# Plain attention of a five-stage image network: tiles 0, 2 and 5 of each image weighed in single precision

## The chip, the cores and the metric

The kernel runs on all eight cores of one Trainium2 chip. Every core computes four of the 32 images with the same program and exchanges nothing with the others. The metric is the device time of the slowest core in microseconds (us). TensorE's clock has two levels in the rows here, 2.4 GHz (granted clock 1.0) and 1.2 GHz (0.5).

## The reference, cut to what matters

`x` is 32 images of 32 x 32 pixels with 64 channels. It goes through a windowed attention block with its feed-forward layer, a gated pair layer, then as 1024 tokens per image through plain attention, an expert layer in which each expert chooses tokens, an attention with projections, and a routed expert layer. The change touches the plain attention alone:

```python
def _L2_attn_ref(seq):
    attn = jnp.einsum('blc,bmc->blm', seq, seq)
    attn = jax.nn.softmax(attn, axis=2)
    out = jnp.einsum('blm,bmc->blc', attn, seq)
    return out
...
t = _to_tokens(x)
t = t + _L2_attn_ref(_ln_t(t))
```

## The kernel before

**The stage.** `stage_attend` (lines 923 to 1161) runs the plain attention of images 0 to 3 of a core, one after the other. An image has 1024 tokens, which are cut into eight tiles of 128 (`NT` = 8). The scores are symmetric, so one block of scores (128 tokens of tile m by all 1024 tokens) serves as the transposed block that the weighing needs.

- `score n m` (TensorE, lines 1119 and 1120): four half-precision matmuls of 512 columns give the 128 x 1024 scores of tile m of image n, in one of two pairs of PSUM banks.
- `exp n m` (ScalarE, line 1063): the exponentials, from PSUM into a single-precision tile. Tile 0 goes into a buffer of its own, `a2_whole`; tiles 1 to 7 go into a ring of four, `a2_ex`.
- `high n m`: the exponentials rounded to half precision (`a2_exh`). ScalarE makes five of an image (tiles 1, 3, 4, 6 and 7, line 1070), VectorE two (tiles 2 and 5, line 1037).
- `low n m` (VectorE, line 1030): what the rounding left, single-precision tile minus high half, as half precision (`a2_exl`).
- `weigh n m` (TensorE): for each of eight groups of 128 output tokens, exponentials (stationary) times the normed tokens of tile m with a column of ones (moving, 65 columns). For tiles 1 to 7 that is three half-precision matmuls per group (lines 1152, 1153, 1155: high by high, high by low, low by high). For tile 0 it is one single-precision matmul per group, straight from `a2_whole` (line 1131); the profile shows each of these as two records. `weigh n 0` does seven of the groups; the eighth, which shares its bank with the other image's sums, is done at the start of `weigh n 1`.
- `sums n` (VectorE, lines 1021 to 1025): divides by the column of sums and adds to the tokens.

**Around it.** `near` and `far` are the parts of the layer norm that precede an image's attention (`far` 0, 2, 3, 6: sum and centring, square and sum of squares, the power on GpSimd at line 103, the multiplication on GpSimd at line 110; `near` 2 and 4: cut into halves, turn, copy). The last steps of the gated pair layer of image 3 (`blocks: last 3 ...`, `gate 3 ...`) run beside image 0 of the attention; the expert layer (`pool`) of images 0 and 1 runs beside images 2 and 3; the attention with projections (`qkv`) comes after.

**What sets the order.** Each engine works through a hand-written list of steps, `ORDER` (lines 2071 to 2435), strictly in that order; semaphores make one engine wait for another. The lists for this stage, cut to the steps that the prediction follows:

```
"tensor": attend: score 1 0, score 1 1, weigh 0 0, ..., weigh 0 7
          attend: score 1 2, score 1 3, score 1 4, score 1 5, score 1 6, near 2 4, weigh 1 0, weigh 1 1, score 1 7, weigh 1 2
          attend: weigh 1 3, weigh 1 4, score 2 0, score 2 1, weigh 1 5, weigh 1 6, score 2 2, score 2 3, score 2 4, score 2 5
          attend: score 2 6, weigh 1 7, weigh 2 0, weigh 2 1, weigh 2 2
          pool: norm_turn 0
          attend: near 3 4, score 2 7, weigh 2 3, weigh 2 4, weigh 2 5, weigh 2 6, score 3 0, score 3 1, weigh 2 7
          pool: norm_turn 1, logits 0 0, logits 0 1
          attend: weigh 3 0, weigh 3 1, score 3 2, ..., score 3 6, weigh 3 2
          pool: turn 0 / attend: score 3 7, weigh 3 3 / pool: gather 0
          attend: weigh 3 4, weigh 3 5, weigh 3 6, weigh 3 7
"scalar": exp 1 0, exp 1 1, high 1 1, last 3 0, near 2 2, exp 1 2, exp 1 3, exp 1 4, high 1 3, high 1 4, exp 1 5, ...
"gpsimd": far 2 3, far 2 6, near 2 2, last 3 1, last 3 2, last 3 3, constants, far 3 3, far 3 6, norm_sumsq 0, ...
```

Of the kernel before, what the change touches and what calls it, by code (L numbers as in the profile page):

```python
# [7 lines left out]
ALU = mybir.AluOpType  # L8
# [5 lines left out]
P = 128  # L14
# [908 lines left out]
def stage_attend(net, d):  # L923

    nc, sem = net.nc, net.sem
    RING, PARTS = 4, 8
    WHOLE = 0
    VECTOR_HIGH = (2, 5)
# [9 lines left out]
    exl = sb("a2_exl", [P, PARTS, TOK], F16)  # L938
# [25 lines left out]
    def low_count(at):  # L964

        i, h, m = at
        return (NT - 1) * (2 * i + h) + m

    def high_count(at):

        i, h, m = at
        before = len([k for k in VECTOR_HIGH if k <= m])
        if m in VECTOR_HIGH:
            return high_v, len(VECTOR_HIGH) * (2 * i + h) + before
        return high_s, (NT - 1 - len(VECTOR_HIGH)) * (2 * i + h) + m - before

    def exps(at):

        return whole[:] if at[2] == WHOLE else ex[:, at[2] % RING]

# [17 lines left out]
    def vector(dve):  # L998
        def near(image, k):
            i, h, _ = tile_of(image, k)  # L1000
            n, w = base + image, wk[h]
            if k == 4:
                take_turned(nc, ln, n + 1, w, ps_t)

        def far(image, k):
            i, h, _ = tile_of(image, k)
            n, w, src = base + image, wk[h], tv[:, i, h]
            if k == 0:
                dve.wait_ge(net.t_ready["t"], 2 * i + h + 1)

                dve.wait_ge(net.norms[h]["normed"], B)
                norm_sum(nc, ln, n + 1, src, w)
                norm_centre(nc, ln, n + 1, src, w)
            if k == 2:
                norm_sumsq(nc, ln, n + 1, w)

        def sums(n):
            at = tile_of(n, NT - 1)
            i, h, _ = at
            dve.wait_ge(weighed, count(at))  # L1020
            nc.vector.reciprocal(rinv[h][:], outs[h][:, :, C]).then_inc(inverted, 1)
            dve.wait_ge(inverted, n + 1)
            nc.vector.tensor_tensor(o[h][:], outs[h][:, :, 0:C], spread(rinv[h][:], C), ALU.mult).then_inc(normed, 1)
            dve.wait_ge(normed, n + 1)
            nc.vector.tensor_tensor(tv[:, i, h], tv[:, i, h], o[h][:], ALU.add).then_inc(added, 1)

        def low_part(n, k):
            at = tile_of(n, k)
            dve.wait_ge(*high_count(at))
            nc.vector.tensor_tensor(exl[:, k], exps(at), exh[:, k], ALU.subtract).then_inc(low, 1)  # L1030

        def high_part(n, k):
            at = tile_of(n, k)
            dve.wait_ge(exped, count(at))
            if past(at, PARTS):
                dve.wait_ge(weighed, count(at, PARTS))
            nc.vector.tensor_copy(exh[:, k], exps(at)).then_inc(high_v, 1)

        return {"near": near, "far": far, "sums": sums, "low": low_part, "high": high_part}

    def scalar(act):
        def near(image, k):
            i, h, _ = tile_of(image, k)
            n, w = base + image, wk[h]
            if k == 2:
                if 2 * i + h >= 2:
                    act.wait_ge(weighed, NT * (2 * i + h - 1))
                cut_high(nc, ln, n + 1, w, w["xn"], high=C)

        def far(image, k):  # L1050
            i, h, _ = tile_of(image, k)
            if k == 2:
                norm_square(nc, ln, base + 2 * i + h + 1, wk[h])

        def exp(n, m):
            at = tile_of(n, m)
            act.wait_ge(scored, count(at))
            if m == WHOLE:
                if past(at, NT - 1):
                    act.wait_ge(weighed, count(at, NT - 1))  # L1060
            elif past(at, RING) and m - RING != WHOLE:
                act.wait_ge(low, low_count(tile_at(at[0], at[1], m - RING)))
            nc.scalar.activation(exps(at), ps_s[:, m % 2], ACT.Exp, bias=shift[:]).then_inc(exped, 1)  # L1063

        def high_part(n, k):
            at = tile_of(n, k)
            act.wait_ge(exped, count(at))
            if past(at, PARTS):
                act.wait_ge(weighed, count(at, PARTS))
            nc.scalar.activation(exh[:, k], exps(at), ACT.Copy).then_inc(high_s, 1)  # L1070

        return {"near": near, "far": far, "exp": exp, "high": high_part}

    def gpsimd(pool):
# [6 lines left out]
        def far(image, k):  # L1081
# [11 lines left out]
    def tensor(pe):  # L1093
# [29 lines left out]
        def weigh(n, k):  # L1123
            ia, ha, _ = at = tile_of(n, k)
            if k == WHOLE:
# [4 lines left out]
            def weigh_whole(g):  # L1130
                return nc.tensor.matmul(outs[ha][:, g], whole[:, P * g:P * g + P], xn1[ha][:, WHOLE],
                                        start=g in FRESH[ha], stop=False, skip_group_check=True)

            if k == WHOLE:
# [3 lines left out]
                for g in range(NT):  # L1138
                    if g != SHARED[ha]:
                        ins = weigh_whole(g)  # L1140
                ins.then_inc(weighed, 1)
                return
            if k == WHOLE + 1:
                if past(at, NT):
                    pe.wait_ge(normed, 2 * ia + ha)
                weigh_whole(SHARED[ha])
            for g in range(NT):
                out = outs[ha][:, g]
                e_high = exh[:, k, P * g:P * g + P]
                e_low = exl[:, k, P * g:P * g + P]  # L1150
# [667 lines left out]
def stage_route(net, d):  # L1818
# [217 lines left out]
    def tensor(pe):  # L2036
# [65 lines left out]
        attend: score 1 0, score 1 1, weigh 0 0, weigh 0 1, weigh 0 2, weigh 0 3, weigh 0 4, weigh 0 5, weigh 0 6, weigh 0 7  # L2102
        attend: score 1 2, score 1 3, score 1 4, score 1 5, score 1 6, near 2 4, weigh 1 0, weigh 1 1, score 1 7, weigh 1 2
        attend: weigh 1 3, weigh 1 4, score 2 0, score 2 1, weigh 1 5, weigh 1 6, score 2 2, score 2 3, score 2 4, score 2 5
        attend: score 2 6, weigh 1 7, weigh 2 0, weigh 2 1, weigh 2 2
# [96 lines left out]
        attend: far 2 2, high 0 5, low 0 5, low 0 6  # L2202
# [12 lines left out]
        pool: max 0, norm_sum 2, prob 0, top 0
        attend: high 3 2
        pool: rest 0
        attend: low 3 2
        pool: mask 0
        attend: low 3 3, high 3 5  # L2220
        pool: turn 0
        attend: low 3 4, low 3 5, low 3 6, low 3 7
# [156 lines left out]
        qkv: score 1 2, score 1 3, cut 1 2, cut 1 3, proj 2 0, score 1 4, cut 1 4, proj 2 1, score 1 5, cut 1 5, norm 3 1  # L2379
        qkv: proj 2 2, score 1 6, cut 1 6, proj 2 3, score 1 7, cut 1 7  # L2380
# [7 lines left out]
        qkv: score 2 7, cut 2 7, score 3 0, score 3 1, cut 3 0, cut 3 1, proj 3 4, score 3 2, score 3 3, cut 3 2, cut 3 3  # L2388
# [23 lines left out]
        qkv: cut 0 7, cut 1 0, norm 2 2, norm 2 3, norm 2 4, cut 1 1, cut 1 2, cut 1 3  # L2412
        qkv: cut 1 4, cut 1 5, cut 1 6, cut 1 7, norm 3 2, norm 3 3, cut 2 0, norm 3 4, cut 2 1
# [233 lines left out]
```

## Time and profile before

| what | value |
|---|---|
| time, median of 3 runs | 426.05 us (424.08 to 427.23) |
| the profiled execution's own time | 429.87 us |
| its span (core 1, the slowest) | 427.7 us |
| spans of the eight cores | 417.1 to 427.7 us |
| busy on core 1 | TensorE 311.1, VectorE 335.4, ScalarE 285.4, GpSimd 245.0 us |

The rows of this document show core 1 unless they say otherwise; times in them count from the start of that core's span. PE is TensorE's matmuls, PEld its weight loads, DVE VectorE, ACT ScalarE, POOL GpSimd. The profiled execution took 2.2 us more than its span, and 3.8 us more than the median of the runs.

### The profile page before, as it was taken

Reading aid. Unit: us, or ns where it says so; the run is one execution under the profiler, and the core shown is the slowest. Engines: PE = TensorE matmul, PEld = TensorE weight load, DVE = VectorE, ACT = ScalarE, POOL = GpSimd, SP = SyncE. Lnnn points to the kernel's source line nnn. Section 1 sums busy time; section 2 is a strip of 40 time slices with the busy share of each in tenths; the row PEclk is TensorE's granted clock in tenths of the full one; section 3 lists DMA queues with packets and bytes.
Section 4 is the critical chain, followed back from the end, with each engine's and each line's share of the span. In section 5 each row is a group of like instructions: output and inputs, shape, how many; then the busy total and the mean of one; then the engine's idle time right before and its main releaser. Section 6 shows DMA issues by size and latency. Waiting matters only on the chain.

```text
span 427.7 us, 10485 instructions; the slowest of 8 cores (417.1 to 427.7 us)
## 1 busy us (share of the span) xinstructions
PE 311.1 (73%) x4328; PEld 215.8 (50%) x4328; DVE 335.4 (78%) x601; ACT 285.4 (67%) x479; POOL 245.0 (57%) x189
## 2 busy tenths in 40 slices
PE   0447698697684758799858864769978998977661
PEld 0323455364562625377545563338867766974210
DVE  3579756868638569879977998797799998778893
ACT  1354658958547279759774942645959778885994
POOL 8445223162745953659970023314578688986796
PEclk9999969889858799899998995689999999999997
DMA  8824323210010011101010010000100000000011
GB/s 169 174 53 103 94 62 97 54 51 2 8 46 1 2 26 25 43 10 26 2 27 2 1 28 14 12 12 3 28 14 14 2 8 10 4 2 2 0 51 49
DMA packets 8649, 14.16 MB, mean 33 GB/s; under 512 B 2516, under 2 KB 3865, under 8 KB 8602
## 3 DMA queue, kind: packets, MB, share of 16 engines
q1 hardware_dynamic: 6008, 8.09, 7.6%
q10 hardware_dynamic: 2594, 5.41, 5.0%
q8 instruction: 34, 0.56, 0.6%
q14 instruction: 13, 0.11, 0.1%
HBM read 7.33 MB, written 1.05 MB: 20 GB/s over the span
## 4 chain that ended last, share of the span: by engine, by line
PE 32%; DVE 28%; ACT 16%; POOL 9%; issue 6%; DMA 3%; SPq 2%; ACTq 1%; POOLq 0%; DVEq 0%
ACT f_mixed_s L2002 5%; DVE a_nmax L1623 5%; DVE a_exl L1030 4%; POOL work_rstd L103 3%; POOL work_hl L124 2%; DVE work_xc L84 2%; PE banks L1760 2%; DMA su_fc<-in_fc_dram 2%; DVE work_xT L149 2%; DVE work_sum L78 2%; PE banks L138 2%; PE banks L826 2%; PE banks L1787 2%; PE banks L1789 2%; ACT bl_gel L656 2%
## 5 line engine op out<-in xcount | busy, mean ns | idle before, releaser
L103 POOL TENSOR_TENSOR work_rstd<-work_ss,nhalf 128x8 f32<-128x8 f32 x28 | 51.0, 1823 | 71.9 <-DVE work_ss L97 71.9
L1695 POOL TENSOR_TENSOR a_prl<-a_pr,a_prh 128x896 f16<-128x896 f32 x32 | 61.2, 1930 | 33.0 <-ACT a_prh L1675 32.9
L1623 DVE TENSOR_REDUCE a_nmax<-banks 128x1 f16<-128x1024 f32 x32 | 39.1, 1223 | 4.5 <-PE banks L1760 3.8
L1670 ACT ACTIVATE a_pr<-banks 128x1024 f32<-128x1024 f32 x32 | 32.2, 1019 | 13.7 <-PE banks L1789 12.7
L1030 DVE TENSOR_TENSOR a_exl<-a_ex,a_exh 128x1024 f16<-128x1024 f32 x28 | 36.8, 1338 | 3.1 <-ACT a_exh L1070 3.1
L124 POOL TENSOR_TENSOR work_hl<-work_xn,work_hl 128x504 f16<-128x504 f32 (+1 forms) x18 | 20.9, 1159 | 23.6 <-ACT work_hl L116 23.6
L1787 PE MATMUL banks<-a_qx,a_kh 128*128 128x128 f16 x256 | 31.9, 222 | 2.1 <-DVE a_qm L1627 2.1
L1789 PE MATMUL banks<-a_qm,a_kl 128*128 128x128 f16 x256 | 31.9, 222 | 0.0
L1063 ACT ACTIVATE a_ex<-banks,shift 128x1024 f32<-128x1024 f32 x28 | 30.3, 1107 | 1.2 <-PE banks L1120 0.9
L1675 ACT ACTIVATE a_prh<-a_pr 128x896 f16<-128x896 f32 x32 | 29.6, 948 | 0.5
L91 ACT ACTIVATE work_sq<-work_xc 128x512 f32<-128x512 f32 x28 | 17.6, 627 | 17.8 <-DVE work_xc L84 17.7
L1119 PE MATMUL banks<-work_xT 128*128 128x512 f16 x64 | 26.1, 409 | 4.1 <-ACT a_ex L1063 4.1
L138 PE MATMUL banks<-half_consts,work_hl 128*128 128x128 f16 x224 | 20.4, 247 | 11.3 <-POOL work_hl L124 8.3
L1787 PEld LDWEIGHTS banks<-a_qx,a_kh 128*128 128x128 f16 x256 | 25.3, 100 | 5.7 <-DVE a_qm L1627 4.4
L2002 ACT ACTIVATE f_mixed_s<-banks,f_gates 128x64 f32<-128x64 f32 x128 | 27.0, 500 | 0.9 <-PE banks L362 0.9
L1789 PEld LDWEIGHTS banks<-a_qm,a_kl 128*128 128x128 f16 x256 | 25.5, 100 | 1.1
L1120 PE MATMUL banks<-work_xT,a_xTb 128*128 128x512 f16 x64 | 26.0, 406 | 0.0
L138 PEld LDWEIGHTS banks<-half_consts,work_hl 128*128 128x128 f16 x224 | 16.2, 111 | 17.9 <-issue 11.8
L1152 PE MATMUL banks<-work_hl,a_exh 128*128 128x65 f16 x224 | 22.6, 196 | 3.2 <-DVE a_exl L1030 3.2
L110 POOL TENSOR_TENSOR work_xn<-work_xc,work_rstd 128x512 f32<-128x512 f32 x22 | 23.7, 1077 | 1.6
L1807 PE MATMUL banks<-a_vl,a_prh 128*128 128x65 f16 x224 | 24.0, 192 | 0.0
L1806 PE MATMUL banks<-a_vh,a_prh 128*128 128x65 f16 x224 | 24.0, 195 | 0.0
(270 smaller groups left out, 1167.8 us busy)
## 6 DMA issues: line engine op xcount, KB each, us to landing
staged<-in_experts_dram ACTq DMA_DIRECT2D x8, 256.0 KB, 3.9
staged<-in_experts_dram ACTq DMA_DIRECT2D x4, 512.0 KB, 3.6
bl_km<-qk_high SPq DMA_DIRECT2D x32, 32.0 KB, 2.0
a_xTb<-work_xT SPq DMA_DIRECT2D x8, 128.0 KB, 2.3
out_dram<-tokens SPq DMA_DIRECT2D x4, 256.0 KB, 2.1
bl_qg<-qk_high SPq DMA_DIRECT2D x12, 64.0 KB, 2.0
tokens<-in_x_dram SPq DMA_DIRECT2D x2, 256.0 KB, 6.8
tokens<-in_x_dram ACTq DMA_DIRECT2D x2, 256.0 KB, 10.3
```

Source lines behind the costliest of these rows:

```text
L103: nc.gpsimd.tensor_tensor(w["rstd"], w["ss"], nhalf, ALU.pow).then_inc(ln["rstd"], 1)
L124: engine.tensor_tensor(w["hl"][:, :, low:low + n], x[:, :, 0:n], w["hl"][:, :, high:high + n], ALU.subtract).then_inc(ln["pair"], 1)
L138: last = nc.tensor.transpose(bank[:, g * P:(g + 1) * P], w["hl"][:, g, 0:2 * C], ident16)
L1030: nc.vector.tensor_tensor(exl[:, k], exps(at), exh[:, k], ALU.subtract).then_inc(low, 1)
L1063: nc.scalar.activation(exps(at), ps_s[:, m % 2], ACT.Exp, bias=shift[:]).then_inc(exped, 1)
L1623: nc.vector.tensor_reduce(nmax[:, g, C:C + 1], ps_a, AX.X, ALU.max, negate=True).then_inc(maxed, 1)
L1670: nc.scalar.activation(pr[:, g % RING], ps_s[:, g % 2], ACT.Exp).then_inc(exped, 1)
L1675: nc.scalar.activation(prh[:, g % RING], pr[:, g % RING, 0:P * SPLIT], ACT.Copy).then_inc(high, 1)
L1695: nc.gpsimd.tensor_tensor(prl[:, r], pr[:, r, 0:P * SPLIT], prh[:, r], ALU.subtract).then_inc(low, 1)
L1787: nc.tensor.matmul(out, kh[h][:, keys], qx[h][:, queries], start=True, stop=False, skip_group_check=True)
L1789: last = nc.tensor.matmul(out, kl[h][:, keys], qm[h][:, queries], start=False, stop=True, skip_group_check=True)
L2002: ins = nc.scalar.activation(mixed_s[:, h, e, g // 2], ps_e[:, g % BANKS, C * e:C * e + C], ACT.Identity, scale=gates[q][h][:, g, e:e + 1])
```

## The change

Tiles 2 and 5 of each image are weighed as tile 0 was: by eight single-precision matmuls (two records each) from the exponentials themselves. Their high halves (both on VectorE) and low halves are no longer made. The ring of exponentials has eight tiles and holds tile 0 too (`a2_whole` is gone); the buffers of halves have five tiles instead of eight. An exponential now waits for the tile that held its place, the same tile of the image before: for its weighing if that was one of 0, 2, 5, else for its low half. GpSimd's multiplication `far n 6` waits for weighing 5 (before: 1) of the image two earlier, since the normed tokens are now read until then. In the lists of steps only VectorE's changes, by the sixteen steps that are gone; those of the other engines hold the same steps in the same order, wrapped differently.

```diff
-    RING, PARTS = 4, 8
-    WHOLE = 0
-    VECTOR_HIGH = (2, 5)
+    RING, PARTS = 8, NT
+    WHOLE = (0, 2, 5)
+    VECTOR_HIGH = ()
+    SPLIT = [m for m in range(NT) if m not in WHOLE]
...
-    exh = sb("a2_exh", [P, PARTS, TOK], F16)
-    whole = sb("a2_whole", [P, TOK], F32)
+    exh = sb("a2_exh", [P, len(SPLIT), TOK], F16)
...
     def exps(at):
-        return whole[:] if at[2] == WHOLE else ex[:, at[2] % RING]
+        return ex[:, (NT * (2 * at[0] + at[1]) + at[2]) % RING]
...
         def exp(n, m):
             at = tile_of(n, m)
             act.wait_ge(scored, count(at))
-            if m == WHOLE:
-                if past(at, NT - 1):
-                    act.wait_ge(weighed, count(at, NT - 1))
-            elif past(at, RING) and m - RING != WHOLE:
-                act.wait_ge(low, low_count(tile_at(at[0], at[1], m - RING)))
+            if past(at, RING):
+                held = tile_at(at[0], at[1], m - RING)
+                if held[2] in WHOLE:
+                    act.wait_ge(weighed, count(held) + (held[2] == 0))
+                else:
+                    act.wait_ge(low, low_count(held))
...
-                    pool.wait_ge(weighed, NT * (2 * i + h - 2) + WHOLE + 2)
+                    pool.wait_ge(weighed, NT * (2 * i + h - 2) + max(max(WHOLE) + 1, 2))
...
-            if k == WHOLE:
+            if k in WHOLE:
                 pe.wait_ge(exped, count(at))
             else:
                 pe.wait_ge(low, low_count(at))
...
+            def weigh_whole(m, g):
+                e = exps(tile_of(n, m))
+                return nc.tensor.matmul(outs[ha][:, g], e[:, P * g:P * g + P], xn1[ha][:, m],
+                                        start=m == 0 and g in FRESH[ha], stop=False, skip_group_check=True)
...
+            if k in WHOLE:
+                for g in range(NT):
+                    ins = weigh_whole(k, g)
+                ins.then_inc(weighed, 1)
+                return
...
     "vector": """
-        attend: low 0 1, near 1 4, high 0 2
-        blocks: last 2 1, gate 3 0
-        attend: low 0 2
-        blocks: gate 3 1
+        attend: low 0 1, near 1 4
+        blocks: last 2 1, gate 3 0, gate 3 1
...
-        attend: far 2 2, high 0 5, low 0 5, low 0 6
+        attend: far 2 2, low 0 6
...
-        attend: sums 0, high 1 2, low 1 2, low 1 3, near 2 4, low 1 4, high 1 5, far 3 0, low 1 5, low 1 6, low 1 7
+        attend: sums 0, low 1 3, near 2 4, low 1 4, far 3 0, low 1 6, low 1 7
```

## Rows read from the trace of the kernel before

**Rows 1.** Chain that ended last, 190 to 262 us, by line
```profile
by line: DVE a_exl L1030 22.5%; issue 9.6%; POOL work_rstd L103 7.2%; DVE a_exh L1037 5.1%; DVE work_sum L78 4.5%; DVE work_xc L84 4.2%; DVE work_ss L97 3.7%; PE banks L1120 3.0%; PE banks L1119 2.9%; DVE work_xT L149 2.8%; POOL xn L110 2.2
```

**Rows 2.** Busy time by window: PE, PEld, DVE, ACT, POOL; granted clock, DMA
```profile
192.00:202.00 10.00, 9.80 (x142) 6.94 (x141) 8.97 (x10) 9.81 (x11) 9.65 (x11) 1.00 0.12 28
202.00:212.00 10.00, 7.96 (x99) 4.34 (x96) 9.96 (x13) 9.09 (x10) 9.40 (x10) 1.00 0.01 2
222.00:232.00 10.00, 7.11 (x96) 4.50 (x96) 7.85 (x9) 4.39 (x5) 2.43 (x2) 0.83 0.12 26
```

**Rows 3.** Timeline of PE: weighings of image 0, then tile 0 of image 2
```profile
182.45 2.09 PE L1131 MATMUL banks<-xn,a_whole 128*128 128x65 f32 x16
184.38 0.19 PE L1152 MATMUL banks<-work_hl,a_exh 128*128 128x65 f16 x1
...
189.45 0.38 PE L1119 MATMUL banks<-work_xT 128*128 128x512 f16 x1
...
211.73 1.98 PE L1131 MATMUL banks<-xn,a_whole 128*128 128x65 f32 x16
213.54 0.19 PE L1152 MATMUL banks<-work_hl,a_exh 128*128 128x65 f16 x1
```

**Rows 4.** Timeline of ACT, images 1 to 3; idle before and its releaser in brackets
```profile
185.36 1.11 ACT L1063 ACTIVATE a_whole<-banks,shift 128x1024 f32<-128x1024 f32 x1 [4.81 <-PE banks L1155]
190.51 3.36 ACT L1063 ACTIVATE a_ex<-banks,shift 128x1024 f32<-128x1024 f32 x3 [0.23 <-PE banks L1120]
...
201.86 1.11 ACT L1063 ACTIVATE a_whole<-banks,shift 128x1024 f32<-128x1024 f32 x1
...
210.10 1.06 ACT L1070 ACTIVATE a_exh<-a_ex 128x1024 f16<-128x1024 f32 x1
214.78 0.63 ACT L116 ACTIVATE work_hl<-work_xn 128x504 f16<-128x504 f32 x1 [3.62 <-POOL work_xn L110]
...
227.42 1.11 ACT L1063 ACTIVATE a_whole<-banks,shift 128x1024 f32<-128x1024 f32 x1 [3.68 <-PE banks L1120]
...
235.77 3.36 ACT L1063 ACTIVATE a_ex<-banks,shift 128x1024 f32<-128x1024 f32 x3 [0.23 <-PE banks L1120]
...
246.10 1.06 ACT L1070 ACTIVATE a_exh<-a_ex 128x1024 f16<-128x1024 f32 x1
```

**Rows 5.** Timeline of PE: weighings 2 5 and 2 6, scores 3 0 and 3 1
```profile
222.24 0.20 PE L1152 MATMUL banks<-work_hl,a_exh 128*128 128x65 f16 x1 [1.11 <-DVE a_exl L1030]
...
224.22 0.23 PE L1152 MATMUL banks<-work_hl,a_exh 128*128 128x65 f16 x1 [1.08 <-DVE a_exl L1030]
...
225.53 0.62 PE L1119 MATMUL banks<-work_xT 128*128 128x512 f16 x1
...
227.22 0.39 PE L1119 MATMUL banks<-work_xT 128*128 128x512 f16 x1
```

**Rows 6.** Groups by line, 162 to 252 us: busy, mean ns, idle before
```profile
L1030 DVE TENSOR_TENSOR a_exl<-a_ex,a_exh 128x1024 f16<-128x1024 f32 x28 | 36.8, 1338 | 3.1 <-ACT a_exh L1070 3.1
L1070 ACT ACTIVATE a_exh<-a_ex 128x1024 f16<-128x1024 f32 x20 | 20.9, 1053 | 0.4
L1131 PE MATMUL banks<-xn,a_whole 128*128 128x65 f32 x64 | 8.0, 280 | 0.0
L1037 DVE CAST a_exh<-a_ex 128x1024 f16<-128x1024 f32 x8 | 6.9, 856 | 0.0
```

**Rows 7.** Timeline of DVE: the division of image 3
```profile
250.51 0.20 DVE L1021 RECIPROCAL a_rinv<-banks 128x8 f32<-128x8 f32 x1
```

**Rows 8.** Timeline of ACT on core 4: tile 0 of images 2 and 3
```profile
194.06 1.11 ACT L1063 ACTIVATE a_whole<-banks,shift 128x1024 f32<-128x1024 f32 x1
...
218.20 1.11 ACT L1063 ACTIVATE a_whole<-banks,shift 128x1024 f32<-128x1024 f32 x1 [2.28 <-PE banks L1120]
```

**Rows 9.** Timeline of POOL: the power of image 3, and a later one
```profile
206.76 2.56 POOL L103 TENSOR_TENSOR work_rstd<-work_ss,nhalf 128x8 f32<-128x8 f32 x1 [0.34 <-DVE work_ss L97]
...
250.67 1.64 POOL L103 TENSOR_TENSOR work_rstd<-work_ss,nhalf 128x8 f32<-128x8 f32 x1 [25.50 <-DVE work_ss L97]
```

More of the change, by code:

```diff
@@ L966, in low_count @@
         i, h, m = at
-        return (NT - 1) * (2 * i + h) + m
+        return len(SPLIT) * (2 * i + h) + len([k for k in SPLIT if k <= m])
     def high_count(at):
@@ L974, in high_count @@
             return high_v, len(VECTOR_HIGH) * (2 * i + h) + before
-        return high_s, (NT - 1 - len(VECTOR_HIGH)) * (2 * i + h) + m - before
+        return high_s, ((len(SPLIT) - len(VECTOR_HIGH)) * (2 * i + h)
+                        + len([k for k in SPLIT if k <= m]) - before)
     def exps(at):
-        return whole[:] if at[2] == WHOLE else ex[:, at[2] % RING]
+        return ex[:, (NT * (2 * at[0] + at[1]) + at[2]) % RING]
     def past(at, lag):
@@ L1029, in low_part @@
             dve.wait_ge(*high_count(at))
-            nc.vector.tensor_tensor(exl[:, k], exps(at), exh[:, k], ALU.subtract).then_inc(low, 1)
+            nc.vector.tensor_tensor(exl[:, SPLIT.index(k)], exps(at), exh[:, SPLIT.index(k)], ALU.subtract).then_inc(low, 1)
         def high_part(n, k):
@@ L2101 @@
         blocks: gate 3 7, gate 3 8
[L2102 to L2105, printed above, removed]
+        attend: score 1 0, score 1 1, weigh 0 0, weigh 0 1, weigh 0 2, weigh 0 3, weigh 0 4, weigh 0 5, weigh 0 6
+        attend: weigh 0 7, score 1 2, score 1 3, score 1 4, score 1 5, score 1 6, near 2 4, weigh 1 0, weigh 1 1
+        attend: score 1 7, weigh 1 2, weigh 1 3, weigh 1 4, score 2 0, score 2 1, weigh 1 5, weigh 1 6, score 2 2
+        attend: score 2 3, score 2 4, score 2 5, score 2 6, weigh 1 7, weigh 2 0, weigh 2 1, weigh 2 2
         pool: norm_turn 0
@@ L2205 @@
         blocks: last 3 1
-        attend: sums 0, high 1 2, low 1 2, low 1 3, near 2 4, low 1 4, high 1 5, far 3 0, low 1 5, low 1 6, low 1 7
+        attend: sums 0, low 1 3, near 2 4, low 1 4, far 3 0, low 1 6, low 1 7
         pool: norm_sum 0
-        attend: far 3 2, low 2 1, high 2 2
+        attend: far 3 2, low 2 1
         pool: norm_sumsq 0
-        attend: low 2 2, low 2 3, sums 1
+        attend: low 2 3, sums 1
         pool: norm_sum 1, norm_turn 0, norm_sumsq 1
-        attend: low 2 4, high 2 5, near 3 4, low 2 5, low 2 6, low 2 7
+        attend: low 2 4, near 3 4, low 2 6, low 2 7
         pool: weights 11, norm_turn 1
         attend: sums 2, low 3 1
[L2215 to L2220, printed above, removed]
+        pool: max 0, norm_sum 2, prob 0, top 0, rest 0, mask 0
+        attend: low 3 3
         pool: turn 0
-        attend: low 3 4, low 3 5, low 3 6, low 3 7
+        attend: low 3 4, low 3 6, low 3 7
         pool: gather 0, norm_sumsq 2
@@ L2378 @@
         qkv: score 0 6, cut 0 6, score 0 7, score 1 0, cut 0 7, cut 1 0, norm 2 1, score 1 1, cut 1 1, norm 2 4
-        qkv: score 1 2, score 1 3, cut 1 2, cut 1 3, proj 2 0, score 1 4, cut 1 4, proj 2 1, score 1 5, cut 1 5, norm 3 1
-        qkv: proj 2 2, score 1 6, cut 1 6, proj 2 3, score 1 7, cut 1 7
+        qkv: score 1 2, score 1 3, cut 1 2, cut 1 3, proj 2 0, score 1 4, cut 1 4, proj 2 1, score 1 5, cut 1 5
+        qkv: norm 3 1, proj 2 2, score 1 6, cut 1 6, proj 2 3, score 1 7, cut 1 7
         route: norm 0 0
@@ L2387 @@
         route: norm 1 2
-        qkv: score 2 7, cut 2 7, score 3 0, score 3 1, cut 3 0, cut 3 1, proj 3 4, score 3 2, score 3 3, cut 3 2, cut 3 3
+        qkv: score 2 7, cut 2 7, score 3 0, score 3 1, cut 3 0, cut 3 1, proj 3 4, score 3 2, score 3 3, cut 3 2
+        qkv: cut 3 3
         route: turn 0 0, norm 2 0
```

48 lines of the change are left out of this document (23 added, 25 removed).

## The prediction

> **What bounds the kernel now.** I read the chain of waits first, then the windows, then the groups by line, and last each engine's timeline through the four images. The chain [rows 1] speaks for VectorE: between 190 and 262 us, 22.5% of it is the low half and 5.1% VectorE's high half. The windows [rows 2] say that this is not the whole story: from 192 to 202 us TensorE (9.80 of 10), ScalarE (9.81), VectorE (8.97) and GpSimd (9.65) are all full. A chain names one engine where several are equally late, so I ask of each stretch what would be late next if VectorE were quicker.
>
> The timelines answer that. On TensorE the eight weighings of image 0 run without a gap from 182.45 to 189.45 us [rows 3]; ScalarE stands idle 4.81 us before exponential 1 0, and exponential 1 2 starts at 190.51, released by the scores that follow these weighings [rows 4]. From there to 211.16 (the end of the piece at 210.10) ScalarE works nearly without a gap: 20.65 us [rows 4]. So TensorE and then ScalarE set image 1, with VectorE only beside them. In image 2 VectorE is late twice: TensorE waits 1.11 and 1.08 us for low halves, at weighings 2 5 and 2 6, and then runs at the lower clock for a while (scores 3 0 take 1.69 us, 225.53 to 227.22) [rows 5]; the granted clock of that window is 0.83 [rows 2]. In image 3 ScalarE is the full one again: from 235.77 to 247.16 us (246.10 and 1.06) [rows 4].
>
> **The change part by part.** *VectorE loses* 8 high halves of 0.856 us and 8 low halves of 1.338 us [rows 6]: 6.9 + 10.7 = 17.6 us of work, the largest number here. Its worth lies between nothing (ScalarE and TensorE full beside it) and its share of the chain. That share: 5.1% of 72 us is 3.7 us of high halves, and 22.5% is 16.2 us of low halves, of which 8 in 28 go, 4.6 us; 8.3 us together [rows 1, 6].
>
> *ScalarE loses nothing.* The high halves of tiles 2 and 5 were VectorE's; ScalarE keeps its 20 [rows 6] and all 32 exponentials.
>
> *TensorE gets more.* Seven half-precision tiles take 184.38 to 189.45, 0.724 us each (24 matmuls of 0.030); a single-precision tile takes 211.73 to 213.54, 1.81 us for its 16 records, at the full clock (182.45 to 184.38, 1.93, for image 0) [rows 3]. Each tile exchanged costs TensorE 1.81 - 0.72 = 1.09 us, eight of them 8.7 us. The bounds are nothing, if all falls into TensorE's idle time, and 8.7 us if none does.
>
> The Trainium skill, FP8 and Floating Point Precision, section TensorE Precision Notes, says that a true single-precision product takes four passes through the array. By that rule alone the exchange would be nearly free for TensorE (the last rival). The measured tile [rows 3] takes nearly twice as much; I go by the rows.
>
> *The new waits* cost nothing by themselves. An exponential waits for the same tile of the image before, and TensorE's list has that weighing ahead of the score that the exponential needs anyway (weigh 1 2 and weigh 1 5 both stand before score 2 2). GpSimd's multiplication for image 2 waits for weighing 0 5 instead of 0 1, about 5 us later. Queued behind it on GpSimd are the cut of image 2 and the last three steps of the gated layer of image 3. The cut could not go earlier than weighing 0 7 in any case, since ScalarE's half of it overwrites what 0 7 reads. The delay of the others is that of weighing 0 7, 2.2 us, and it ends at ScalarE's square for image 3, which in ScalarE's list stands behind high 2 1 and is late by more than that anyhow. Bounds: 0 to 2.2 us; I take 0.
>
> *The sum, as a walk along the lists*, with each step's lag against the trace of core 1. Before image 0's weighings the stretch hangs on GpSimd's steps of the gated layer; I take 0 there (at best half a microsecond less, where VectorE's steps made GpSimd slower).
>
> - Image 0: weighings 0 2 and 0 5 are in the gapless run of [rows 3]. It ends 2 x 1.09 = 2.2 us later, and with it exponential 1 2.
> - Image 1: ScalarE's full stretch moves as a whole by 2.2. Weighing 1 2 stands before score 2 0 in a gapless piece of TensorE: exponential 2 0 goes from 201.86 to about 205.1, lag 3.3. Weighing 1 5 stands before score 2 2: lag 4.0. From here ScalarE waits for TensorE.
> - Image 2: weighing 1 7 starts 4.1 late, and weighing 2 2 adds 1.1. ScalarE's and GpSimd's wait of 3.62 us before the cut at 214.78 [rows 4] takes up part of the lag: the turn behind weighing 2 2 and score 2 7 are 3.4 late.
> - Then the lag shrinks. Weighing 2 5 needs no low half any more, and 2 6 finds its own ready: the 1.11 and 1.08 go. TensorE has had no long gap, so I take the full clock: weighing 2 6 (1.31 us from 224.22 to 225.53) and score 3 0 (1.69) go back to 0.72 us and to about half, 1.4 less. Against that stands 1.1 for tile 5. Lag at exponential 3 0 (227.42): 3.4 - 2.2 - 1.4 + 1.1 = 0.9 us.
> - Image 3: ScalarE's full stretch carries 0.9 on. VectorE is done with its expert-layer steps some 1.7 us earlier, but its next low half waits for ScalarE. Weighing 3 5 makes TensorE's tail longer, 1.0 at its end; the division (250.51) [rows 7], which VectorE's own queue held before, comes 0.6 later, and the first matmuls of the expert layer 0.9.
>
> Core 1 had the lower clock there; core 4 did not: from exponential 2 0 to 3 0 it took 24.14 us (194.06 to 218.20) [rows 8] against 25.56 on core 1 (201.86 to 227.42) [rows 4]. It has 1.4 us less to win back: lag 0.9 + 1.4 = 2.3. Which core will be the slowest I cannot tell from one execution; I take the middle, some 1.5 us. What follows the stage is unchanged and hangs on it, so the lag stays. The profiled execution would go from 429.87 to 431.4; set against the median of the runs, 426.05 + 1.5 = 427.5 us.
>
> **The rivals.** *VectorE does set the end* (chance 0.14). For it: the chain [rows 1], and 9.96 of 10 from 202 to 212 us [rows 2]. Against it: ScalarE's 20.65 us without a gap. It would have the chain's 8.3 us, less the 2.2 that image 0 costs for certain: 426.05 - 6.1 = 420.0 us. It decides where ScalarE finds its scores ready in images 1 and 2 although TensorE is 2.2 late.
>
> *TensorE gives nothing back* (0.13). One place, weighings 2 3 to 2 7. If low halves 2 6 and 2 7 are as late as the rest, the two waits move to them, and if the gap at the turn still lowers the clock, the 1.4 us stay lost. Then the lag of 4.1 goes through to the end, with 1.0 for image 3: 426.05 + 5.1 = 431.2 us. For it: low 2 7 needs the last exponential of the image, which is 3.4 late. Against it: one exchanged tile stands between as cover. It decides from a lag of about 3 us at exponential 3 0.
>
> *GpSimd is what matters* (0.05). Its power took 2.56 us beside VectorE's work and 1.64 later without [rows 9]. Two powers of this kind and a multiplication stand between the sum of squares and the cut for which ScalarE waited 3.62 us [rows 4]; with some 2.4 us saved there, and TensorE's lag hidden, 426.05 - 2.4 = 423.6 us. Against it: the square that starts this piece is late by 3.3. The Trainium skill, GPSIMD Engine Reference, section Key points, says that GpSimd shares its SBUF interfaces with VectorE and is disturbed by instructions with two SBUF inputs or in a two-port mode. By that rule, the rows on the power agree.
>
> *A single-precision product costs no more than four half-precision matmuls* (0.02). At 0.030 us each, a tile would take 0.97 us, 0.24 more than now; the lag at exponential 2 0 would be some 0.7, and the waits that go [rows 5] would outweigh it: about 425 us. Against it: the 1.81 us that such a tile takes now [rows 3].
>
> That the change does not do what it says can be left out: sixteen steps are gone from VectorE's list.
>
> **How the numbers follow.** The forecast has 0.66. A measurement of this kernel tells about 1% (4.26 us) from no change. Faster by more than 1%, below 421.8: most of the first rival, 0.13. Slower by more, above 430.3: the second rival and the upper tail of the walk, 0.14. The rest, 0.73, lies within. The forecast's own range is 425.5 to 429.5. To leave out no more than 2 in 10 the stated range goes to 421.0, into the first rival, and to 431.5, past the second.
>
> **What would show it.** Right: records of line 1131's successor 192 instead of 64, at 0.113 us each; no gap in TensorE from 182 to some 191.6 us; exponential 1 2 about 2.2 later after exponential 1 0 than before (5.15 us between them); 19.8 us instead of 16.5 between exponentials 1 0 and 2 0, about 23.1 instead of 25.56 (core 1) or 24.14 (core 4) between 2 0 and 3 0, and the same length for image 3; VectorE with long gaps; ScalarE waiting for TensorE in image 2; full clock from 222 to 232 us. Wrong: a shorter way from 1 0 to 2 0, or a way from 2 0 to 3 0 above 25 us.

## The result, and the profile after

The changed kernel takes 429.24 us (median of 13 runs, 427.2 to 432.27) against 425.75 us of the kernel before, measured beside it (median of 13, 424.08 to 431.28): ratio 1.0084, 95% interval 1.0058 to 1.0109. That is 3.6 us slower (2.5 to 4.6), under 1% but clear of no change; the forecast was 1.5 slower. Here and below, ratios and intervals leave out the runs in which the cores of a die took longer at a lower clock.

The page of the changed kernel (slowest core, here core 6): span; busy time, share and instructions by engine; the chain that ended last by engine; and two groups by line with their idle time.

```profile
span 425.9 us, 10335 instructions; the slowest of 8 cores (417.5 to 425.9 us)
...
PE 316.2 (74%) x4264; PEld 223.4 (52%) x4264; DVE 321.7 (76%) x585; ACT 285.5 (67%) x479; POOL 242.1 (57%) x189
...
PE 42%; DVE 21%; ACT 18%; issue 6%; POOL 5%; DMA 3%; SPq 3%; ACTq 1%; POOLq 0%; DVEq 0%
...
L1031 DVE TENSOR_TENSOR a_exl<-a_ex,a_exh 128x1024 f16<-128x1024 f32 x20 | 27.2, 1362 | 9.6 <-ACT a_exh L1073 9.3
```

VectorE does 13.7 us less (321.7 against 335.4) and now waits 9.3 us for high halves where it waited 3.1 [rows 6]. ScalarE is where it was. TensorE has 5.1 us more busy time by this count, in which the pipelined ends of matmuls overlap.

What took the chain, 190 to 262 us, by line; it answers to [rows 1]:

```profile
by line: PE banks L1136 22.5%; PE banks L1122 10.3%; ACT a_ex L1066 9.2%; PE banks L1123 9.1%; PE banks L1162 5.3%; PE banks L1163 5.0%; PE banks L1165 5.0%; issue 3.2%; PE banks L1466 2.8%; PE banks L138 2.7%; PE banks L1479 2.2%; DVE work
```

The low half (22.5% before) is not among the leading lines any more. The single-precision weighing, line 1136, leads in its place; that it has the same 22.5% is chance.

TensorE's timeline of the changed kernel for image 0 shows the price; it answers to [rows 3]:

```profile
180.67 1.90 PE L1136 MATMUL banks<-xn,a_ex 128*128 128x65 f32 x16
182.40 0.19 PE L1162 MATMUL banks<-work_hl,a_exh 128*128 128x65 f16 x1
183.13 1.98 PE L1136 MATMUL banks<-xn,a_ex 128*128 128x65 f32 x16
184.94 0.19 PE L1162 MATMUL banks<-work_hl,a_exh 128*128 128x65 f16 x1
...
186.39 1.98 PE L1136 MATMUL banks<-xn,a_ex 128*128 128x65 f32 x16
188.21 0.19 PE L1162 MATMUL banks<-work_hl,a_exh 128*128 128x65 f16 x1
...
189.66 0.38 PE L1122 MATMUL banks<-work_xT 128*128 128x512 f16 x1
```

Tiles 2 and 5 take 1.81 and 1.82 us (183.13 to 184.94, 186.39 to 188.21), as worked out. The run has no gap and lasts 8.99 us instead of 7.00.

ScalarE's timeline on the same core, which answers to [rows 4]; the pieces at 183.39, 203.08 and 225.66 begin with exponentials 1 0, 2 0 and 3 0:

```profile
183.39 2.12 ACT L1066 ACTIVATE a_ex<-banks,shift 128x1024 f32<-128x1024 f32 x2 [5.16 <-PE banks L1165]
190.72 3.36 ACT L1066 ACTIVATE a_ex<-banks,shift 128x1024 f32<-128x1024 f32 x3 [0.23 <-PE banks L1123]
...
203.08 2.12 ACT L1066 ACTIVATE a_ex<-banks,shift 128x1024 f32<-128x1024 f32 x2 [1.04 <-PE banks L1123]
...
215.10 0.63 ACT L116 ACTIVATE work_hl<-work_xn 128x504 f16<-128x504 f32 x1 [2.16 <-POOL work_xn L110]
...
225.66 2.12 ACT L1066 ACTIVATE a_ex<-banks,shift 128x1024 f32<-128x1024 f32 x2 [1.44 <-PE banks L1123]
```

Exponential 1 2 starts 7.33 us after 1 0, against 5.15. Exponential 2 0 waits 1.04 us for its scores where it had waited for nothing. From 1 0 to 2 0 it is 19.69 us, from 2 0 to 3 0 22.58.

The same distances were read on all eight cores, for every kernel of this study (e1 to e9 are the experiments below), as differences between the starts of such rows of ScalarE's timeline. "Mask" is the copy `f_prob<-f_mask` near the end of image 3. In brackets stands the number of cores:

| kernel | 0 0 to 1 0, us | 1 0 to 2 0 | 2 0 to 3 0 | 3 0 to mask | ratio to before (95%) |
|---|---|---|---|---|---|
| before | 21.1 (5), 22.8 to 23.1 (3) | 16.5 | 24.1 to 25.6 | 16.6 (8) | 1 |
| changed | 21.9 (4), 23.0 to 24.9 (4) | 19.7 | 22.6 | 16.6 (5), 19.4 to 19.5 (3) | 1.0084 (1.0058 to 1.0109) |
| e1 | 21.4 (5), 22.9 to 23.2 (3) | 19.7 | 22.6 | 16.6 (5), 19.4 to 19.5 (3) | 1.0048 (1.0018 to 1.0078) |
| e2 | 21.9 (5), 23.3 to 23.6 (3) | 19.7 | 22.6 | 16.6 (8) | 1.0018 (0.998 to 1.0056) |
| e3 | 21.9 (6), 23.6 to 24.9 (2) | 16.5 | 22.9 to 23.6 | 16.6 (8) | 1.0009 (0.997 to 1.0048) |
| e4 | 21.1 (7), 22.8 (1) | 19.7 | 24.0 to 25.0 | 16.6 (5), 17.3 to 17.5 (3) | 1.0038 (1.0006 to 1.0071) |
| e5 | 21.1 (6), 22.8 (2) | 16.5 | 23.3 to 24.3 | 16.6 (5), 19.5 (3) | 1.0018 (0.9988 to 1.0048) |
| e6 | 21.4 (5), 23.1 to 23.2 (3) | 19.7 | 22.6 | 16.6 (8) | 1.0029 (0.9993 to 1.0066) |
| e7 | 21.1 (8) | 16.5 | 22.8 to 24.3 | 16.6 (8) | 0.9963 (0.9938 to 0.9988) |
| e8 | 21.1 (7), 23.1 (1) | 16.5 | 23.2 to 24.3 | 16.6 (8) | 1.0003 (0.9969 to 1.0037) |
| e9 | 21.1 (6), 23.1 (2) | 16.5 | 24.2 to 25.5 | 16.6 (8) | 0.9984 (0.9959 to 1.0008) |

Means over the eight cores, before and after: 21.8 and 22.8, 16.5 and 19.7, 24.65 and 22.6, 16.6 and 17.7. So the middle two columns, which are the walk's (the prediction's sum, step by step), give +3.2 - 2.1 = +1.1 us. Two columns that the walk had left alone give +1.0 and +1.1. From the mask to the end it is 0.4 less. Together that is 2.8 us for a mean core, within the interval of what the slowest core shows. The sum leaves out the stretch ahead of exponential 0 0, where both kernels do the same steps: it lasts from 152.6 to 162.3 us on the cores of these two executions, with means of 158.0 and 156.0. The same sum, taken for each kernel of the table, lies within the interval of its ratio, for e4 and e8 close to the end of it.

The granted clock of each stretch tells the cores of a column apart. In the first column it is 1.00 on every core of the short group and 0.86 to 0.93 on the long ones. In the last it is 1.00 wherever 16.6 stands, 0.82 at 19.4 to 19.5 and 0.96 at 17.3 to 17.5. From 2 0 to 3 0 it is 0.93 on four cores of the kernel before (24.5 to 25.6 us; the other four took about 24.15) and 1.00 on all eight of the changed one.

Two things thus stood to be explained: the way to exponential 1 0, and image 3 on three cores.

### The profile page after: what moved, and what is told of

Its sections match the earlier page's. It is cut to its first block, busy times and chain, and to the rows that moved or that the text cites. A ratio compares the mean times of both kernels' runs of the same rounds, so it can differ in the third digit from the quotient of the medians.

```text
span 425.9 us, 10335 instructions; the slowest of 8 cores (417.5 to 425.9 us)
## 1 busy us (share of the span) xinstructions
PE 316.2 (74%) x4264; PEld 223.4 (52%) x4264; DVE 321.7 (76%) x585; ACT 285.5 (67%) x479; POOL 242.1 (57%) x189
## 3 DMA queue, kind: packets, MB, share of 16 engines
HBM read 7.33 MB, written 1.05 MB: 20 GB/s over the span
## 4 chain that ended last, share of the span: by engine, by line
PE 42%; DVE 21%; ACT 18%; issue 6%; POOL 5%; DMA 3%; SPq 3%; ACTq 1%; POOLq 0%; DVEq 0%
ACT f_mixed_s L2012 5%; PE banks L1136 5%; DVE a_nmax L1633 5%; ACT a_ex L1066 2%; PE banks L1122 2%; PE banks L138 2%; DVE work_xT L149 2%; PE banks L1770 2%; PE banks L1123 2%; DVE work_xc L84 2%; DMA su_fc<-in_fc_dram 2%; PE banks L826 2%; PE banks L1797 2%; SPq L469 2%; PE banks L1799 2%
## 5 line engine op out<-in xcount | busy, mean ns | idle before, releaser
L1680 ACT ACTIVATE a_pr<-banks 128x1024 f32<-128x1024 f32 x32 | 32.2, 1019 | 13.7 <-PE banks L1799 12.7
L1066 ACT ACTIVATE a_ex<-banks,shift 128x1024 f32<-128x1024 f32 x32 | 34.3, 1107 | 9.1 <-PE banks L1165 5.2
L124 POOL TENSOR_TENSOR work_hl<-work_xn,work_hl 128x504 f16<-128x504 f32 (+1 forms) x18 | 20.9, 1160 | 24.1 <-ACT work_hl L116 24.1
L1031 DVE TENSOR_TENSOR a_exl<-a_ex,a_exh 128x1024 f16<-128x1024 f32 x20 | 27.2, 1362 | 9.6 <-ACT a_exh L1073 9.3
L91 ACT ACTIVATE work_sq<-work_xc 128x512 f32<-128x512 f32 x28 | 17.6, 628 | 18.0 <-DVE work_xc L84 17.9
L1797 PEld LDWEIGHTS banks<-a_qx,a_kh 128*128 128x128 f16 x256 | 25.6, 101 | 5.7 <-DVE a_qm L1637 4.4
L138 PE MATMUL banks<-half_consts,work_hl 128*128 128x128 f16 x224 | 19.3, 238 | 11.7 <-POOL work_hl L124 8.7
L1123 PE MATMUL banks<-work_xT,a_xTb 128*128 128x512 f16 x64 | 25.5, 399 | 0.0
L97 DVE TENSOR_REDUCE work_ss<-work_sq 128x8 f32<-128x520 f32 x28 | 19.3, 688 | 7.5 <-ACT work_sq L91 7.3
L149 DVE COPY work_xT<-banks 128x1024 f16<-128x1024 f16 x24 | 16.5, 688 | 10.9 <-PE banks L138 9.6
```

Of the source, the lines that this page charges most:

```text
L138: last = nc.tensor.transpose(bank[:, g * P:(g + 1) * P], w["hl"][:, g, 0:2 * C], ident16)
L1123: ins = nc.tensor.matmul(out, xTb[ha][:, tok], z, start=False, stop=True)
L1680: nc.scalar.activation(pr[:, g % RING], ps_s[:, g % 2], ACT.Exp).then_inc(exped, 1)
L1797: nc.tensor.matmul(out, kh[h][:, keys], qx[h][:, queries], start=True, stop=False, skip_group_check=True)
```

## The experiments

**The way to exponential 1 0 (e1).** Timelines of VectorE and GpSimd on core 0, first of the kernel before:

```profile
165.19 1.26 DVE L1030 TENSOR_TENSOR a_exl<-a_ex,a_exh 128x1024 f16<-128x1024 f32 x1
166.93 0.69 DVE L578 SCALAR_TENSOR_TENSOR bl_u<-bl_th,banks 128x512 f32<-128x512 f32 x1 [0.47 <-ACT bl_th L669]
...
165.45 2.16 POOL L730 TENSOR_TENSOR bl_scaled_y<-work_xn,rows 128x512 f32<-128x512 f32 x1
167.69 1.27 POOL L733 TENSOR_TENSOR tokens<-bl_scaled_y,rows 128x512 f32<-128x512 f32 x1
169.08 1.15 POOL L124 TENSOR_TENSOR work_hl<-bl_u,work_hl 128x512 f16<-128x512 f32 x1
```

Then the same core in the changed kernel:

```profile
165.22 2.18 DVE L1031 TENSOR_TENSOR a_exl<-a_ex,a_exh 128x1024 f16<-128x1024 f32 x1
167.32 0.67 DVE L578 SCALAR_TENSOR_TENSOR bl_u<-bl_th,banks 128x512 f32<-128x512 f32 x1
...
165.02 1.29 POOL L730 TENSOR_TENSOR bl_scaled_y<-work_xn,rows 128x512 f32<-128x512 f32 x1
166.39 2.14 POOL L733 TENSOR_TENSOR tokens<-bl_scaled_y,rows 128x512 f32<-128x512 f32 x1
169.46 1.59 POOL L124 TENSOR_TENSOR work_hl<-bl_u,work_hl 128x512 f16<-128x512 f32 x1 [0.93 <-ACT work_hl L116]
```

Before, low half 0 3 started first: it took 1.26 us, and GpSimd's scaling 2.16. In the changed kernel VectorE has nothing to do for tile 0 2 ahead of it, GpSimd is 0.43 us earlier, its scaling comes first (1.29) and now the low half takes 2.18. The gated layer's step at line 578, which stands behind the low half in VectorE's list, is 0.39 us late. GpSimd's adding behind the scaling takes 2.14 us instead of 1.27, and its cut at line 124 takes 1.59 instead of 1.15. The late step and the longer cut follow each other on the way to exponential 1 0: 0.39 + 0.44 = 0.8 us. The Trainium skill, SBUF — State Buffer, section SBUF: two separate sides, says that VectorE and GpSimd share a pair of ports as an exclusive lock: of a VectorE instruction with two SBUF inputs and a GpSimd instruction that reads SBUF, whichever starts first holds it for the whole instruction. The low half and the scaling in the two pairs of rows agree: the order of the starts decides which of the two is the long one.

The edit moves the low half behind the gated layer's steps:

```diff
         blocks: last 2 1, gate 3 0, gate 3 1
-        attend: low 0 3
         blocks: gate 3 4, gate 3 5
-        attend: far 2 0
+        attend: low 0 3, far 2 0
```

> The changed kernel with one step of VectorE moved: low half 0 3 goes behind the two steps of the gated layer (gate 3 4, gate 3 5) that it stood ahead of. Collision theory: with tile 0 2 gone GpSimd's add to the tokens starts early enough to run beside low 0 3, both take some 2.2 us, the gated layer's turn is 0.8 us late, and the way from exponential 0 0 to 1 0 grew from 21.13 to 21.92 us on the cores at the full clock. Then here it is 21.2 us or less, and the whole some 0.8 us less than the changed kernel (ratio to before 1.006 to 1.007). Rival, the ring of eight and its wait on weighing 0 1: 21.9 us as in the changed kernel.

Core 0 in e1:

```profile
166.46 1.29 POOL L730 TENSOR_TENSOR bl_scaled_y<-work_xn,rows 128x512 f32<-128x512 f32 x1
167.83 1.28 POOL L733 TENSOR_TENSOR tokens<-bl_scaled_y,rows 128x512 f32<-128x512 f32 x1
170.54 1.40 POOL L124 TENSOR_TENSOR work_hl<-bl_u,work_hl 128x512 f16<-128x512 f32 x1 [1.43 <-ACT work_hl L116]
```

Scaling and adding now take 1.29 and 1.28 us, and the way is 21.4 us instead of 21.9. It was to be 21.2 or less: 0.5 of the 0.8 us was this collision. The other 0.25 us is the cut at line 124, which still takes 1.40 us where it took 1.15, now beside the moved low half (169.71 to 170.92 us). e4 shows the rest from another side: with VectorE's old order it is 21.1 again, although the ring of eight and its waits are there. So the waits of the ring cost nothing. The kernel as a whole came out at 1.0048, lower than expected by more than 0.5 us can explain; its interval overlaps that of the changed kernel, so nothing is taken from it.

**Image 3 (e2).** Windows of the changed kernel on core 0 (19.4 us) and on core 2 (16.6 us), cut at the same distance from exponential 3 0; the columns are those of [rows 2]:

```profile
222.00:224.50 2.50, 1.22 (x9) 0.33 (x9) 2.43 (x5) 1.51 (x2) 0.00 (x0) 1.00 0.01 3
224.50:227.00 2.50, 2.50 (x17) 2.50 (x17) 2.44 (x6) 1.00 (x2) 0.00 (x0) 0.66 0.00 0
227.00:232.00 5.00, 5.00 (x35) 2.72 (x35) 4.81 (x10) 1.94 (x3) 0.00 (x0) 0.50 0.00 0
```

```profile
224.90:227.40 2.50, 1.22 (x9) 0.33 (x9) 2.43 (x5) 1.52 (x2) 0.00 (x0) 1.00 0.01 3
227.40:229.90 2.50, 2.50 (x41) 2.50 (x41) 2.44 (x6) 1.00 (x2) 0.00 (x0) 1.00 0.00 0
229.90:234.90 5.00, 4.45 (x25) 1.59 (x22) 4.81 (x10) 4.64 (x6) 0.00 (x0) 1.00 0.01 2
```

Both cores do the same up to there: for 2.5 us TensorE is busy 1.22, in the waits ahead of the logits. Behind them core 0 runs at the lower clock (0.66, then 0.50), core 2 at the full one. On core 0 weighing 3 0 and the scores behind it fall into it, and ScalarE, which is to be full here, is busy 1.94 of 5 us instead of 4.64.

The edit fills the waits with matmuls into a bank that the next score overwrites; nothing else changes:

```diff
+        def fill(n, m):
+            at = tile_of(n, m)
+            pe.wait_ge(exped, count(at))
+            for j in range(3):
+                nc.tensor.matmul(ps_s[:, m % 2, 0:512], wk[at[1]]["xT"][:, 0:P], wk[at[1]]["xT"][:, 0:512],
+                                 start=True, stop=True)
...
-        pool: norm_turn 1, logits 0 0, logits 0 1
+        pool: norm_turn 1
+        attend: fill 3 0
+        pool: logits 0 0
+        attend: fill 3 0
+        pool: logits 0 1
```

> The changed kernel with three matmuls of 512 columns, whose result nobody reads, in each of the two waits of TensorE between the turn of the expert layer and the second logits. Clock theory: in the changed kernel these waits (0.8 us each) bring the lower clock to weighing 3 0 and the scores behind it on some cores, and there the way from exponential 3 0 to the mask is 19.4 instead of 16.6 us. Then here every core shows 16.6 to 16.8 us, and the whole is 0 to 2 us less than the changed kernel. Rival, the longer weighings themselves or ScalarE make the 19.4: two to four of the eight cores show it here too.

All eight cores show 16.6 us. On core 2 of e2 the window 218 to 224 us, which holds the waits, has TensorE busy and the clock full:

```profile
218.00:224.00 6.00, 5.84 (x60) 3.20 (x59) 4.94 (x7) 4.36 (x5) 0.37 (x1) 1.00 0.00 1
```

In e6 to e9, with the same fill, it is 16.6 on all eight again, while three of eight are at 19.4 to 19.5 in the changed kernel, in e1 and in e5, which have none. So the lower clock makes the longer image 3, and the waits ahead of the logits bring it on. They do not do so everywhere: the kernel before and e3 have the same waits and 16.6 on all eight cores, and core 2 above keeps the full clock behind them. What decides between the cores stays open. (The three cores of e4 at 17.3 to 17.5 are another case: on its core 0 the granted clock is 0.89 from 221 to 222 us already, ahead of exponential 3 0 at 223.85, and 1.00 from 226 on.) The ratio falls to 1.0018, by 2.8 us; the expectation had 0 to 2, and the mean core gained 1.1 here; the rest is what the slowest core gains beyond the mean, or spread.

**Relief and price apart (e3, e4).** e3 keeps VectorE's relief and gives TensorE its old work back:

```diff
-            if k in WHOLE:
-                for g in range(NT):
-                    ins = weigh_whole(k, g)
-                ins.then_inc(weighed, 1)
-                return
+            part = SPLIT.index(k - 1 if k in WHOLE else k)
             for g in range(NT):
                 out = outs[ha][:, g]
-                e_high = exh[:, SPLIT.index(k), P * g:P * g + P]
-                e_low = exl[:, SPLIT.index(k), P * g:P * g + P]
+                e_high = exh[:, part, P * g:P * g + P]
+                e_low = exl[:, part, P * g:P * g + P]
```

(The high half of the next image's tiles 1 and 4 waits for one more weighing, so that it doesn't overwrite what is still read.)

> The changed kernel, with tiles 2 and 5 weighed by 24 half-precision matmuls on the halves of tiles 1 and 4 (so their own weights are left out of the result): VectorE's relief stays and TensorE's price goes. TensorE theory: exponential 1 0 to 2 0 back to 16.5 us, 2 0 to 3 0 some 23 us, image 3 16.6 us, in all 0 to 2 us less than the kernel before (ratio 0.995 to 1.002). Rival, VectorE sets the end of this stage: the chain's 8 us come out, ratio about 0.98.

With the relief and without the price, 1 0 to 2 0 is 16.5 us again, to the hundredth what it was before, and 2 0 to 3 0 22.9 to 23.6, about 1.4 less than before in the mean (23.2 against 24.65). That is all that 17.6 us of VectorE's work were worth here, about 1.0 of it waits and the rest the clock of [rows 2], which came back on all cores but one; the chain's 8.3 were not there to be had. As a whole the kernel is at 1.0009, since the collision of e1 is in it too (21.9).

e4 is the reverse: TensorE's price stays, and VectorE makes the halves after all, into a spare buffer (8 high halves of 0.824 us and 8 low ones of 1.301):

```diff
+            if k in WHOLE:
+                dve.wait_ge(spare_high, spare_count(at))
+                nc.vector.tensor_tensor(spare[1][:], exps(at), spare[0][:], ALU.subtract).then_inc(spare_low, 1)
+                return
...
+            if k in WHOLE:
+                if spare_count(at) > 1:
+                    dve.wait_ge(spare_low, spare_count(at) - 1)
+                nc.vector.tensor_copy(spare[0][:], exps(at)).then_inc(spare_high, 1)
+                return
```

> The changed kernel, with VectorE still making high and low halves of tiles 2 and 5, into a buffer that nobody reads, at their old places in its list: TensorE's price stays and VectorE's relief goes. TensorE theory: exponential 1 0 to 2 0 still 19.7 us, 2 0 to 3 0 22.6 to 24 us, image 3 16.6 or 19.4 us; against the changed kernel -1 to +1.5 us (ratio to before 1.006 to 1.012), and 0 0 to 1 0 back at 21.1 us if the collision theory holds. Rival, the relief was worth its 8 us of the chain and the price of TensorE is that much larger: ratio 1.02 or more.

1 0 to 2 0 is 19.7 us with or without the relief: TensorE alone sets it. 2 0 to 3 0 rises from 22.6 to 24.0 to 25.0, so the relief is worth 1.4 us or more there. Then it is given back: 0 0 to 1 0 is 21.1 instead of 21.9. The ratio, 1.0038, lies below the 1.006 to 1.012 that I expected and below that of the changed kernel, though the intervals overlap: as the list stands, sixteen instructions that nobody needs show no cost.

**One tile alone (e5), and with the fill (e7, e8, e9).** If the exchange pays only where TensorE waited for VectorE, one tile should be enough: tile 5 of image 2, in the kernel before with its ring of four.

```diff
+    EXTRA = ((1, 0, 5),)
...
-                act.wait_ge(low, low_count(tile_at(at[0], at[1], m - RING)))
+                held = tile_at(at[0], at[1], m - RING)
+                if held in EXTRA:
+                    act.wait_ge(weighed, count(held))
+                else:
+                    act.wait_ge(low, low_count(held))
...
+            if at in EXTRA:
+                for g in range(NT):
+                    ins = nc.tensor.matmul(outs[ha][:, g], exps(at)[:, P * g:P * g + P], xn1[ha][:, k],
+                                           start=False, stop=False, skip_group_check=True)
+                ins.then_inc(weighed, 1)
+                return
...
-        attend: low 2 4, high 2 5, near 3 4, low 2 5, low 2 6, low 2 7
+        attend: low 2 4, near 3 4, low 2 6, low 2 7
```

> The kernel before, with the exchange for one tile alone: tile 5 of image 2, where TensorE waited for VectorE's low halves. The theory that the exchange pays only where TensorE stands idle behind VectorE: exponential 1 0 to 2 0 stays 16.5 us, 2 0 to 3 0 falls from 24.15 to 25.57 to between 22.8 and 23.6 us on every core, image 3 stays 16.6 us; in all 0.6 to 2 us less than the kernel before (ratio 0.995 to 0.999). Rival, the two waits only move to the next weighings: 2 0 to 3 0 at 24 us or more, ratio 1.000 or above.

1 0 to 2 0 stays at 16.5 and 2 0 to 3 0 falls to 23.3 to 24.3, by 0.9 in the mean; four cores stay above 24, the rival's number, at a granted clock of 0.93 over the stretch, and the expected 22.8 to 23.6 holds on the other four alone. And image 3 is at 19.5 us on three cores, as in the changed kernel. Core 5 of e5, in the windows where weighing 3 0 and the scores behind it stand:

```profile
227.00:232.00 5.00, 5.00 (x40) 4.01 (x39) 4.71 (x10) 1.25 (x2) 0.00 (x0) 0.50 0.01 3
```

So the saving goes into the lower clock, and the ratio is 1.0018. e7 adds the fill of e2.

> The kernel with the exchange for tile 5 of image 2 alone, and TensorE's two waits ahead of the logits filled with unread matmuls as in e2. Clock theory: image 3 is 16.6 us on every core (19.5 on three of eight without the fill), 2 0 to 3 0 stays at 23.2 to 24.3 us; in all some 1 us less than the kernel before, ratio 0.995 to 0.999. Rival, a part of the exchange itself makes image 3 longer: two to four cores at 19.5 us again, ratio 1.000 to 1.004.

Ratio 0.9963 (0.9938 to 0.9988): the one version here whose interval lies below that of no change, by 1.6 us. Image 3 is 16.6 us on all eight cores. The spread of 2 0 to 3 0 goes with the clock once more (0.93 over this stretch on the three cores at 24.1 to 24.3 us, 1.00 on the other five): on core 0 (24.3 us) TensorE is busy throughout the 7 us ahead of exponential 3 0 at a granted clock of 0.78, on core 7 (22.8 us) less busy at 1.00.

```profile
211.00:218.00 7.00, 7.00 (x97) 5.81 (x95) 5.57 (x5) 3.18 (x5) 4.59 (x3) 0.78 0.18 40
```

```profile
212.00:219.00 7.00, 6.43 (x105) 5.40 (x106) 6.62 (x7) 4.66 (x5) 5.01 (x4) 1.00 0.18 40
```

e8 puts one more fill into the wait ahead of it:

```diff
         pool: norm_turn 0
-        attend: near 3 4, score 2 7
+        attend: fill 2 5, near 3 4, score 2 7
```

> The same with three more unread matmuls in the wait of TensorE between the turn of the expert layer and the turn of image 3. Clock theory: the spread of 2 0 to 3 0 (23.2 to 24.3 us) is the lower clock as well, and it goes: 23.2 to 23.4 us on every core, image 3 16.6 us, ratio 0.993 to 0.998. Rival, the spread has another reason: 2 0 to 3 0 still up to 24.3 us on some cores.

It does not help: 24.3 us on two cores still, both at a granted clock of 0.93, ratio 1.0003. Three matmuls there are not enough or not in the right place; which is open. The mean of 2 0 to 3 0 is the same as in e7 (23.61 us against 23.65), so the ratio of e7 may owe something to luck: by the table's sums e7 and e8 are both 1.2 us faster than the kernel before. Some 0.5 to 0.7 of that is the full clock on more cores between exponentials 0 0 and 1 0, a stretch that neither edit touches. e9 has the fill of e2 in the kernel before, without any exchange.

> The kernel before, with nothing changed but the unread matmuls of e2 in TensorE's two waits ahead of the logits: what of e7 is the fill, and what the one exchanged tile? If the tile is what pays: 2 0 to 3 0 stays at 24.1 to 25.6 us, image 3 at 16.6, ratio 0.998 to 1.001. Rival, the fill by itself pays: ratio 0.997 or less.

2 0 to 3 0 stays at 24.2 on most cores, image 3 at 16.6, as expected. The tile is thus what shortens 2 0 to 3 0 in e7. The ratio is 0.9984 (0.9959 to 1.0008), and its interval overlaps that of e7, so how much of e7's 0.4% is the tile, the ratios alone don't settle. The means of 2 0 to 3 0 (24.3 in e9, 23.65 in e7) put the tile at 0.7 us.

**Both mends (e6)** put e1 and e2 together into the changed kernel.

> The changed kernel with both mends, the low half behind the gated layer's steps and the matmuls that fill TensorE's waits. If the collision and the lower clock are all that stands between the forecast and the measured time, what is left is the lag of the walk: 0 0 to 1 0 at 21.4 us (23 on some cores), 1 0 to 2 0 at 19.7, 2 0 to 3 0 at 22.6, image 3 at 16.6 on every core, ratio to before 1.001 to 1.004. Rival, a cost of the change outside these stretches: ratio 1.006 or more with the same lengths.

1.0029 (0.9993 to 1.0066), which holds the 1.1 us of the walk within its interval; 16.6 us for image 3 on every core. No further cost of the change shows.

## Why the prediction was right where it was, and where not

- *The bound.* Right: VectorE led the chain of [rows 1], and taking its work away moved the chain, not the end. e3 put a number on it, 1.4 us in place of the rival's 8.3. The rival on GpSimd falls too: its power for image 3 takes 2.56 us in the changed kernel as in the one before. (The 1.64 us that were set against it were not free of VectorE's work either: the division of image 3 begins at 250.51 [rows 7].)
- *TensorE's price.* Right in size: 1.81 and 1.82 us a tile where 1.81 was read from tile 0 [rows 3], so that the eight tiles cost TensorE the 8.7 us of the sum.
- *The new waits at nothing.* Right: e4 has all of them and its first stretch is the old 21.1 us; e3 has them too and its second is the old 16.5.
- *The walk.* Its points came out as forecast or a little better. Image 0's run ended 2.0 late (2.2 forecast); 1 0 to 2 0 took 19.69 us (19.8); 2 0 to 3 0 22.58 (23.1), at the full clock and with both waits of [rows 5] gone. In image 2 the lag at the turn behind weighing 2 2 was 3.05 us (counted from exponential 1 0), where I had 3.4. The walk's part of the mean core is +1.1 us, where +1.5 was forecast.
- *"I take 0 there", before image 0's weighings.* This step failed. I had looked at what VectorE's missing steps take from GpSimd, and only to the good. GpSimd came earlier, as I wrote, and ran into the next low half. It cost 0.8 us on the cores at the full clock, and 1.0 in the mean; the difference is the lower clock, which four cores had there in this execution and three in that of the kernel before.
- *Image 3 "carries 0.9 on".* This failed on three cores of eight. I had followed the lower clock where the kernel before showed it, ahead of exponential 3 0, and taken it as won back. It was won back: none of the eight cores had it there any more. But three of them (0, 1 and 7) fell to it later, behind the waits for the logits, where it costs 2.8 us: 1.1 in the mean. e2 shows that the waits bring it on. Why the kernel before, with the same waits, showed it there on no core stays open.

The direction and the range held; the size was under half, because two terms that I had set to zero were each worth about as much as the walk itself. The rival in which TensorE gives nothing back (5.1 us slower) is nearer to the measured 3.6 than the forecast's 1.5, but not for its reason: the waits and the clock of image 2 did come back.

## What to carry to other kernels

An engine that leads the chain may be covered by two others just behind it: walk each in-order list through the stage before pricing the relief, and exchange work only at the places where the cheap engine really waits for the dear one (one tile of 32 and the fill, e7, beat the eight tiles, 0.9963 against 1.0084).
## What was not expected of the hardware

A single-precision matmul of 65 columns costs TensorE 0.226 us (1.81 us for eight), against 0.030 for the half-precision one: over seven times as much, so that three half-precision products come out at two fifths of it. And when VectorE's 1.2 us subtraction meets GpSimd's 1.3 us scaling, only one of them gets slower: in the two meetings shown, whichever started second took some 2.2 us.
